# Attention with scores in one bank of 512 columns and two of 1536, and a single output bank

### Which function is being tuned?

```python
def _L0_attn_ref(hidden_states, Wqkv_w, Wqkv_b, out_w, out_b):     # H = 16, HD = 128
    qkv = hidden_states @ Wqkv_w.T + Wqkv_b                       # x: (4, 4096, 2048)
    qkv = qkv.reshape(b, s, 3, H, HD)
    q, k, v = (qkv[:, :, 0], qkv[:, :, 1], qkv[:, :, 2])
    scores = jnp.einsum('bthd,bshd->bhts', q, k) * softmax_scale
    attn = jax.nn.softmax(scores, axis=-1)
    ctx = jnp.einsum('bhts,bshd->bthd', attn, v)
    return ctx.reshape(b, s, d) @ out_w.T + out_b
...
x = x + _layernorm(_L0_attn_ref(_layernorm(x), ...))
x = x + _layernorm(_L0_ffn_ref(_layernorm(x), ...))   # one matmul with fake-quantised input, weight and output
```

### What was edited?

The seven PSUM banks for scores are now psA (one bank, 512 columns, the first 128 keys of each block) and two psS of three banks (1536 columns, the other 384 keys). ScalarE makes for each block one exponential of 512 and one of 1536 columns, where it made two of 1024. TensorE issues the four shifts together, behind one wait, for the exponential of psA in the block before; with the bank of psS two blocks apart this wait covers it too. The context has one bank, psO: the first values of a tile wait until VectorE has copied the context of the tile before (`raw_ok`), and they are made in block 2 (block 1 has three matmuls of values, block 2 five). The four matmuls of the sums are issued behind the scores of block 4 and write into a psS tile; the shifts of block 5 wait until VectorE has inverted the sums. VectorE inverts ahead of the addition of P[3], quantises behind that of P[4] (was P[2]), and normalises behind that of P[5] (was P[0] and P[1]).

```diff
--- before.py
+++ after.py
@@ -186,9 +186,9 @@
     st1.close()
 
     ps3 = ExitStack()
-    psS = [ps3.enter_context(nc.psum_tensor("psS%d" % i, [128, 1024], F32)) for i in range(3)]
-    psO = [ps3.enter_context(nc.psum_tensor("psO0", [128, 512], F32)),
-           ps3.enter_context(nc.psum_tensor("psO1", [128, 512], F32))]
+    psS = [ps3.enter_context(nc.psum_tensor("psS%d" % i, [128, 1536], F32)) for i in range(2)]
+    psA = ps3.enter_context(nc.psum_tensor("psA", [128, 512], F32))
+    psO = ps3.enter_context(nc.psum_tensor("psO", [128, 512], F32))
     ps3.close()
     ps1 = ExitStack()
     psT = [ps1.enter_context(nc.psum_tensor("psT0", [128, 2048], BF16)),
@@ -586,66 +586,62 @@
             if n == 0:
                 e.wait_ge(proj_ev, 320)
             if g == 0:
-                if t >= 2:
-                    e.wait_ge(rd_ok, t - 1)
+                if t >= 1:
+                    e.wait_ge(raw_ok, t)
                 if t % 4 == 0:
                     e.wait_ge(v_ld[h % 2], 32 * (h // 2 + 1))
-            for j in range(2):
-                kc = 2 * g + j
-                mm = e.matmul(psO[t % 2][:], Vh[h % 2][:, kc * 128:(kc + 1) * 128],
-                              P[g // 2][:, g % 2 * 1024 + j * 512:g % 2 * 1024 + (j + 1) * 512],
+            for j in ((1, 2, 3) if g % 2 else (0,)):
+                kc = g // 2 * 4 + j
+                mm = e.matmul(psO[:], Vh[h % 2][:, kc * 128:(kc + 1) * 128], P[g // 2][:, j * 512:(j + 1) * 512],
                               start=(kc == 0), stop=(kc == 31), skip_group_check=True)
             mm.then_inc(pv_mm, 1)
 
-        def scores(n):
-            t, g = n // NG, n % NG
-            p, qt = t // 4 % 2, t % 4
-            for j in range(2):
-                kc = 2 * g + j
-                mm = e.matmul(psS[n % 3][:, j * 512:(j + 1) * 512], Kh[p][:, kc * 128:(kc + 1) * 128],
-                              Qh[p][:, qt * 512:(qt + 1) * 512], start=False, stop=True)
-            mm.then_inc(s_mm, 1)
-
-        def shifts(n, half):
-
-            t = n // NG
-            p, qt = t // 4 % 2, t % 4
-            for j in range(2):
-                r = 64 * half + 32 * j
-                e.matmul(psS[n % 3][:, j * 512:(j + 1) * 512], onesm[r:r + 1, :],
-                         negc[p][r:r + 1, qt * 512:(qt + 1) * 512], start=True, stop=False,
-                         tile_position=(r, 0))
-
+        def bank(M, j):
+
+            return psS[M % 2][:, (j - 1) * 512:j * 512] if j else psA[:]
+
+        M = 0
         for t in range(NT):
             h, qt = t // 4, t % 4
             p = h % 2
+            q = slice(qt * 512, (qt + 1) * 512)
             if qt == 0:
                 e.wait_ge(k_ld[p], 16 * (h // 2 + 1))
                 e.wait_ge(q_ld[p], 32 * (h // 2 + 1))
             for m in range(NP):
-                n = t * NG + 2 * m
+                if M == 0:
+                    e.wait_ge(proj_ev, 319)
+                else:
+                    e.wait_ge(p_exp, 2 * M - 1)
+                if t >= 1 and m == DEN_P + 1:
+                    e.wait_ge(rd_ok, t)
+
+                for j in range(4):
+                    r = 32 * j
+                    e.matmul(bank(M, j), onesm[r:r + 1, :], negc[p][r:r + 1, q], start=True, stop=False,
+                             tile_position=(r, 0))
+                for j in range(4):
+                    kc = 4 * m + j
+                    mm = e.matmul(bank(M, j), Kh[p][:, kc * 128:(kc + 1) * 128], Qh[p][:, q],
+                                  start=False, stop=True)
+                    if j in (0, 3):
+                        mm.then_inc(s_mm, 1)
                 if t >= 1 and m == DEN_P:
 
-                    e.wait_ge(raw_ok, t)
                     e.wait_ge(den_ok, t)
+                    e.wait_ge(p_exp, 2 * M)
                     for c in range(4):
-                        mm = e.matmul(psO[(t - 1) % 2][:, c:c + 1], accb[:, c:512:4],
-                                      onesm[:, 0:1], start=True, stop=True, skip_group_check=True)
+                        mm = e.matmul(psS[(M + 1) % 2][:, c:c + 1], accb[:, c:512:4], onesm[:, 0:1],
+                                      start=True, stop=True, skip_group_check=True)
                     mm.then_inc(den_mm, 1)
-                if n >= 4:
-                    e.wait_ge(p_exp, n - 2)
-                if n == 2:
-                    e.wait_ge(proj_ev, 318)
-                shifts(n, 0)
-                if n >= 2:
-                    e.wait_ge(p_exp, n - 1)
-                shifts(n + 1, 1)
-                scores(n)
-                scores(n + 1)
-                if n >= 4:
-                    values(n - 3)
-                if n >= 2:
-                    values(n - 2)
+
+                if m == 2:
+                    values(2 * M - 4)
+                if M >= 2:
+                    values(2 * M - 3)
+                if m != 1 and M >= 1:
+                    values(2 * M - 2)
+                M += 1
         n = NT * NG
         e.wait_ge(p_exp, n)
         for k in (3, 2, 1):
@@ -686,7 +682,7 @@
                     if i == 0 and fg == 0:
 
                         e.wait_ge(den_ok, NT)
-                        e.matmul(psS[2][:, 0:512], onesm[:], accb[:], start=True, stop=True).then_inc(den_mm, 1)
+                        e.matmul(psA[:], onesm[:], accb[:], start=True, stop=True).then_inc(den_mm, 1)
                     if i == 2 and fg == 2:
                         turn_quantised(0)
             if i >= 2:
@@ -860,11 +856,12 @@
         def keep_context(t):
 
             v.wait_ge(pv_mm, NG * (t + 1))
-            v.tensor_copy(raw[t % 2][:], psO[t % 2][:]).then_inc(raw_ok, 1)
+            v.tensor_copy(raw[t % 2][:], psO[:]).then_inc(raw_ok, 1)
 
         def invert_sums(t):
             v.wait_ge(den_mm, t + 1)
-            v.reciprocal(rdT[t % 2][:], psO[t % 2][:, 0:4]).then_inc(rd_ok, 1)
+
+            v.reciprocal(rdT[t % 2][:], psS[(NP * (t + 1) + DEN_P + 1) % 2][:, 0:4]).then_inc(rd_ok, 1)
 
         def normalise_context(t):
             v.wait_ge(rd_ld, 16 * (t + 1))
@@ -880,16 +877,16 @@
                 keep_context(t - 1)
             v.wait_ge(p_exp, n + 4)
             v.tensor_add(acc[:], P[0][:], P[1][:]).then_inc(acc_ok, 1)
-            if t >= 2:
-                normalise_context(t - 2)
             for m in range(2, NP):
+                if m == DEN_P - 1 and t >= 1:
+                    invert_sums(t - 1)
                 v.wait_ge(p_exp, n + 2 * m + 2)
                 v.drain()
                 v.tensor_add(acc[:], acc[:], P[m][:]).then_inc(acc_ok, 1)
-                if m == 2 and 2 <= t < 50:
+                if m == DEN_P and 2 <= t < 50:
                     quant_kernel((t - 2) // 3, (t - 2) % 3)
-                if m == DEN_P and t >= 1:
-                    invert_sums(t - 1)
+                if m == DEN_P + 1 and t >= 2:
+                    normalise_context(t - 2)
             v.drain()
             v.tensor_add(acc2[:], acc[:, 0:1024], acc[:, 1024:2048])
             v.drain()
@@ -898,11 +895,11 @@
             v.tensor_add(accb[:], acc2[:, 0:512], acc2[:, 512:1024]).then_inc(den_ok, 1)
         normalise_context(NT - 2)
         v.wait_ge(den_mm, NT)
-        v.reciprocal(rdB[(NT - 1) % 2][:], psS[2][:, 0:512])
+        v.reciprocal(rdB[(NT - 1) % 2][:], psA[:])
         v.wait_ge(pv_mm, NG * NT)
         v.wait_ge(ctx_st[1], 256)
         v.drain()
-        v.tensor_mul(ctxst[(NT - 1) % 2][:], psO[(NT - 1) % 2][:], rdB[(NT - 1) % 2][:]).then_inc(ctx_ev, 1)
+        v.tensor_mul(ctxst[(NT - 1) % 2][:], psO[:], rdB[(NT - 1) % 2][:]).then_inc(ctx_ev, 1)
 
 
         v.memset(var2[:], 1.0)
@@ -1081,8 +1078,10 @@
                 if t >= 1 and g % 2 == 0 and g != 2:
 
                     s.wait_ge(acc_ok, 7 * (t - 1) + max(1, g // 2))
-                s.activation(P[g // 2][:, g % 2 * 1024:(g % 2 + 1) * 1024], psS[n % 3][:], AF.Exp,
-                             scale=SMS).then_inc(p_exp, 1)
+                if g % 2 == 0:
+                    s.activation(P[g // 2][:, 0:512], psA[:], AF.Exp, scale=SMS).then_inc(p_exp, 1)
+                else:
+                    s.activation(P[g // 2][:, 512:2048], psS[n // 2 % 2][:], AF.Exp, scale=SMS).then_inc(p_exp, 1)
                 n += 1
```

### What did one profiled run look like?

How to read it: one execution, slowest core, us unless ns; L and a number is a source line. 1 busy time by engine, 2 the same in 40 slices (tenths; PEclk the granted TensorE clock), 3 DMA queues, 4 the chain that set the end, 5 groups by cost and what they waited for, 6 DMA issues and landing times.

```text
span 2873.6 us, 41325 instructions; the slowest of 8 cores (2857.2 to 2873.6 us)
## 1 busy us (share of the span) xinstructions
PE 2789.8 (97%) x14589; PEld 1217.4 (42%) x14589; DVE 1664.0 (58%) x2251; ACT 1336.8 (47%) x1361; POOL 57.0 (2%) x106
## 2 busy tenths in 40 slices
PE   6999999999999999999999999999999978999996
PEld 3444444444444444444444443443444423444442
DVE  6545444444432122377776776776766645888887
ACT  5423200000000000388888888888888862444443
POOL 1000000000010000000000000000000000000000
PEclk9999999999999999999999999999999999999998
DMA  8665523232312212434343334333332463223231
GB/s 246 160 151 146 129 81 101 83 104 81 96 39 69 68 39 76 101 76 78 71 76 78 76 74 88 79 72 87 74 62 60 83 87 76 59 59 88 59 81 59
DMA packets 205223, 249.48 MB, mean 87 GB/s; under 512 B 119052, under 2 KB 174464, under 8 KB 192096
## 3 DMA queue, kind: packets, MB, share of 16 engines
q1 hardware_dynamic: 182744, 199.47, 26.9%
q0 software_dynamic: 17856, 44.74, 9.8%
q10 hardware_dynamic: 4424, 2.64, 0.3%
HBM read 221.88 MB, written 67.39 MB: 101 GB/s over the span
## 4 chain that ended last, share of the span: by engine, by line
PE 89%; DMA 5%; DVE 2%; ACT 1%; DVEq 1%; issue 1%; SPq 0%; ACTq 0%; POOL 0%; POOLq 0%
PE psF L520 22%; PE psS L605 16%; PE psF L513 14%; PE psO L595 14%; PE psF L699 7%; PE psY L683 7%; PE psS L615 7%; DMA xst<-x 2%; DMA rdh<-rdT 1%; DMA rdB<-rdh 1%; DVEq L887 1%; PE psT L504 1%; PE psN L531 1%; PE psQ L663 0%; DMA wvb<-wv 0%
## 5 line engine op out<-in xcount | busy, mean ns | idle before, releaser
L1084 ACT ACTIVATE P<-psS 128x1024 bf16<-128x1024 f32 x1024 | 992.8, 1022 | 474.9 <-PE psS L605 463.0
L520 PE MATMUL psF<-h1fm,wfc 128*128 128x512 bf16 x3072 | 672.4, 380 | 1.9 <-ACT h1fm L1027 1.9
L888 DVE TENSOR_TENSOR acc<-acc,P 128x2048 bf16<-128x2048 bf16 x384 | 470.6, 1225 | 135.7 <-ACT P L1084 106.6
L595 PE MATMUL psO<-P,Vh 128*128 128x512 bf16 x2048 | 527.9, 380 | 11.3 <-DVE rdT L867 10.3
L605 PE MATMUL psS<-Qh,Kh 128*128 128x512 bf16 x2048 | 532.7, 383 | 0.0
L520 PEld LDWEIGHTS psF<-h1fm,wfc 128*128 128x128 bf16 x3072 | 297.1, 98 | 364.8 <-issue 14.0
L513 PE MATMUL psF<-wvb,h1fm 128*128 128x512 bf16 x1984 | 431.5, 380 | 2.5 <-ACT h1fm L1027 1.8
L743 DVE TENSOR_SCALAR qk<-psF,bqkv_sb 128x512 bf16<-128x512 f32 x192 | 143.9, 751 | 364.0 <-PE psF L520 358.1
L595 PEld LDWEIGHTS psO<-P,Vh 128*128 128x128 bf16 x2048 | 200.4, 98 | 254.9 <-issue 15.1
L513 PEld LDWEIGHTS psF<-wvb,h1fm 128*128 128x128 bf16 x1984 | 193.6, 98 | 235.9 <-issue 5.6
L735 DVE TENSOR_TENSOR vst<-psF,bvB 128x512 bf16<-128x512 f32 x128 | 88.0, 691 | 310.9 <-PE psF L513 290.2
(11 more groups left out here) (128 smaller groups left out, 1452.2 us busy)
## 6 DMA issues: line engine op xcount, KB each, us to landing
xst<-x SPq DMA_DIRECT2D x24, 1024.0 KB, 9.0
wfc<-wqk POOLq DMA_DIRECT2D x32, 512.0 KB, 5.7
ktst<-kernT SPq DMA_DIRECT2D x16, 1024.0 KB, 8.1
khh<-qk SPq DMA_DIRECT2D x128, 128.0 KB, 1.8
kst<-kern SPq DMA_DIRECT2D x16, 1024.0 KB, 12.0
out<-zt SPq DMA_DIRECT2D x16, 1024.0 KB, 5.0
rdB<-rdh SPq DMA_DIRECT2D x63, 256.0 KB, 6.4
Kh<-khh SPq DMA_DIRECT2D x15, 1024.0 KB, 9.9
```

Source lines behind the costliest of these rows:

```text
L520: mm = e.matmul(psB[n % 4], wfc[fc % 2][:, dc * 128:(dc + 1) * 128], h1fm[:, dc * 4096 + tt * 512:dc * 4096 + (tt + 1) * 512], start=(dc = ...
L595: mm = e.matmul(psO[t % 2][:], Vh[h % 2][:, kc * 128:(kc + 1) * 128], P[g // 2][:, g % 2 * 1024 + j * 512:g % 2 * 1024 + (j + 1) * 512], s ...
L888: v.tensor_add(acc[:], acc[:], P[m][:]).then_inc(acc_ok, 1)
L1084: s.activation(P[g // 2][:, g % 2 * 1024:(g % 2 + 1) * 1024], psS[n % 3][:], AF.Exp, scale=SMS).then_inc(p_exp, 1)
```

### How fast was the old version?

| what | before |
|---|---|
| time, median of 3 runs | 2871.41 us (2871.33 to 2874.70) |
| the profiled execution's own time, its span on the slowest core | 2875.63 us, 2873.6 us |
| TensorE matmul busy | 2789.8 us (97%) |
| VectorE busy | 1664.0 us (58%) |
| ScalarE busy | 1336.8 us (47%) |
| 1600 to 1800 us, in the middle of attention: PE, DVE, ACT busy | 198.51, 142.32, 170.50 us of 200 |
| granted TensorE clock there | 1.00 |
| chain that ended last: scores, values, shifts of attention | 16%, 14%, 7% of the span |

### Did it help?

New time over old: 0.9824, so faster.

The changed kernel takes 2821.94 us (median of 6 runs) against 2871.37 us before; the ratio is 0.9824, 95% interval 0.9811 to 0.9838, so it is 1.8% faster. The profiled execution after took 2820.17 us with a span of 2818.2 us on the slowest core, core 5. Some executions of each kernel ran in a slower state of the chip (one of the six after, at 2992.45 us); the ratios leave those out, and every core shown comes from a part of the chip that was not slowed.

What follows compares the result with a forecast made beforehand. The prediction took attention to be bound by TensorE's chain, paced by the exponential loop at 2.24 us a block. From 2871.37 us, 40 us gained in 448 blocks against some 4 us of costs gave 2835 us, range 2817 to 2861 us.

Steps and rivals of the forecast that it cites:

- the main mechanism: Attention blocks: the loop exponential, shifts, scores, exponential sets 2.24 us; waiting only for a 512-column exponential gives 2.15 us.
- The estimate of ScalarE's durations: Attention exponentials on ScalarE: 0.60 us for 512 and 1.45 us for 1536 columns, from 1022 ns at 1024, 1870 at 2048.
- the block term: Attention blocks not behind sums: the wait ends about 0.6 us sooner, saving 0.09 us in each of 448, 40 us.
- its costs: Attention: some 4 us lost to less hidden weight loads of the sums and occasional waits for VectorE's psO copy or inversion.
- The rival forecast: Attention: VectorE, late by quantisation or early inversion, holds TensorE 1 us in 64 tiles, 64 us, about 2896 us; slower 0.08.

### Why was the prediction right, and what it left out?

The prediction said 2835 us (2817 to 2861) and the time is 2821.9 us. The direction and the main mechanism are right. The gain of 49 us is larger than the 36 us forecast, mainly because VectorE's new order is worth some 10 us by itself, a term that the prediction put at nothing; a few more lie behind attention.

**The block was set by an exponential, not by TensorE's work, although TensorE showed 97% busy.** The prediction read this from two kinds of block: where the exponential that frees the last bank had long ended, the four shifts took 0.33 us in the chain of waits, elsewhere 0.42 us. This is the main cause of the outcome: an ordinary block took 2.25 us before and takes 2.16 us with the change. With the old banks and both waits, but exponentials of 768 in place of 1024 columns (which leaves out a part of softmax), the block fell to 2.16 us too, and the kernel to 0.9884 of its time, 33 us less. With the two waits merged into one on the same exponential nothing was gained (1.0002), and with a second, already met wait put into the changed kernel nothing was lost (0.9834 beside 0.9824). So what counts is when the event comes, not how many waits stand in the queue. The 512-column exponential begins after the first of the four scores and takes 0.60 us, and it ends 0.69 us ahead of the shifts that wait for it. The 1024-column one of the block before ended at 1604.84 us, and what waits for such an end starts about 0.1 us behind it (with all four shifts on it, at 1605.52 us behind an end at 1605.41 us). So the first pair of shifts, which waited for an older exponential, loaded at 1604.89 us and the second pair too late to load beside it: four weights in 0.19 us in place of 0.10 us.

**The estimate of ScalarE's durations.** 0.60 and 1.45 us were forecast from the two lengths in the profile; 597 and 1451 ns were measured. The Trainium skill, page ScalarE: Activation LUTs, section What ACT_TABLE_LOAD costs, states 186 ns + 0.833 ns a column for an activation with immediate scale and bias. An estimate from these figures is 612 and 1465 ns; this trace agrees within 15 ns (597 and 1451 ns).

**The size of the block term and of its costs.** 40 us were forecast for the ordinary blocks and 4 us for costs, 36 us net. Measured on the tile: 17.95 - 17.41 = 0.54 us, 34 us over 63 tiles. The blocks give 8 times 2.16 = 17.28 us, 0.67 us under the tile before, and the sums between scores and values take 0.13 us of it back (their block takes 2.29 us). So the gross gain is 42 us and the costs are 8 us, not 4; they lie at the sums. The net, 34 us against 36 us, is so close because the gain and the costs were both put too low. Against this, eight or nine blocks on each core of the kernel before took 2.53 us, 0.28 us too long, and are gone: about 2 us, whose cause isn't known.

**The term that was missing.** The prediction's sum had no term for the end of attention and saw VectorE's new order only as a risk. It is a gain of its own: with that order alone, in the kernel before, the time fell to 0.9968 (0.9954 to 0.9982), 9 us. The inverted sums go through HBM, a store and a load that spreads them. In the middle of attention these land after 2.5 and 6.8 us, but after 11.2 and 14.2 us in the last tiles, where 6 MB of output weights are loaded at the same time; that the weights are the reason is likely by the timing, but no run moved them. Before, the normalisation wanted the inverse at the head of a tile, 7.2 us behind the inversion (1609.12 to 1616.34 us in a tile in which TensorE waited for nothing), and VectorE stood up to 15.46 us for it. Its next inversion came late, TensorE waited for that (5.01 us at one place) and then ran a block slowly, at a granted clock of 0.50 (1.2 GHz). Placed two thirds into the tile, the wait came behind that inversion; with the order alone changed, TensorE waited for VectorE on none of the eight cores in attention. The mistake was to read the middle of the stage and carry it to the end: in the trace of before, VectorE's waits for this DMA add up to 120.8 us, up to 15.5 us at once, and its last tiles hold the term. The Trainium skill, page DMA: Bandwidth & Descriptors, section Queues, rings and completion order, states that each DMA engine serves the queue rows it has work for in turn, packet by packet. The traces agree in so far as the small transfers did land beside the busy queue, and not behind all of it, but the load took about twice and the store four times as long; no run isolates how the engines share their time.

The changed kernel has not quite got rid of it. On its two slowest cores VectorE still waits 4.8 us for the inverse near the end, copies the context late, and TensorE stands 2.66 us with the one bank psO, which makes the tile 4.4 us longer.

**The rival forecast, that VectorE holds TensorE 1 us in each of 64 tiles (2896 us).** It didn't come true for the kernel as changed: TensorE waits for VectorE only once in attention on the slowest core, 2.7 us. The prediction argued this from VectorE's busy share (142 us of 200), which doesn't settle it: the share hardly differs between the orders (149.02 us of 200 in the changed kernel, 148.89 us with the old order put back). With quantisation and normalisation put back to their old places in the changed kernel, TensorE waited for the inversion in 17 tiles of one core up to 2260 us (6.1 us) and 8.8 us once more at the end, and the ratio was 0.9952 (0.9915 to 0.9989) in place of 0.9824. That is 36 us more. On that core 8 us are late inversions and 11 us the stall at the end; about 15 us of the 36 us have no explanation. The bank change makes the inversion urgent (0.71 us from its start to the next block's shift weights, 1608.08 to 1608.79 us), so the new banks need VectorE's new order: without it they keep only 14 of the 49 us.

**The sum.** Attention, as a median over the cores, took 1163.6 us before. It took 1127.8 us with the shorter exponentials alone (36 us less, cores 0 to 3) and 1153.1 us with the new order alone (10.5 us less). Together that is 46 us, and the changed kernel's 1115.8 us are 48 us less. So the two causes account for nearly all of the gain within attention, and they add up.

**What stays open.** After attention the changed kernel is a few microseconds shorter (499 to 501 us against 502 to 507 us). That goes with the new banks and not with VectorE's order: with the new order alone it took 501 to 508 us, and with the new banks and the old order 499 us on the one core read. The output projection waits less for the stored context (2.2 us against 8.7 us before its first matmuls on the slowest cores), but no run isolated the reason.

### What carries over to other kernels?

An engine that shows as full can still be paced by a loop through another one: compare a block in which the releaser was long done with an ordinary one, and look where the starts differ. Then make the event come earlier (a smaller first piece with a buffer of its own), since dropping the wait gives nothing. And place a wait for a round trip by DMA behind what others wait for, by its worst landing time in the stage and not by the median: 25 us here at the end of attention, 9 us in its middle.

### What did the runs show of the hardware?

Waits that are already met were free on TensorE: 510 of them, one in nearly every block, left the tile at 17.41 us.

In two places a stall cost more than its length. These are stretches of the kernel before around its stall of 5.01 us (PE busy, granted clock, DMA share, GB/s):

```profile
2300.00:2317.00 17.00, 17.00 (x97) 1.00 1.09 144
2317.00:2323.00 6.00, 1.30 (x6) 0.88 0.97 84
2323.00:2328.30 5.30, 4.99 (x14) 0.50 1.03 113
2328.30:2341.00 12.70, 12.70 (x74) 1.00 0.89 115
```

After TensorE had stood for 5 us, the granted clock was 0.50 (1.2 GHz) for the next 5.3 us and then 1.00 (2.4 GHz) again; the two blocks from 2316.41 us on, with the stall in them, took 7.84 + 4.07 us where 4.5 us are usual. So 7.4 us were lost by a wait of 5.01 us. In the changed kernel a wait of 2.66 us, with a granted clock of 0.69 from 2284.50 to 2290.00 us, made its tile 4.4 us longer.
